# Score and maximum passes in clusters of three, in a kernel of layer norm, attention and routed experts

## The chip, the cores and the metric

The kernel runs on one core of one Trainium2 chip. The metric is the device time of one execution in microseconds (us). A core has TensorE (PE in the profile; its weight loads have a row of their own, PEld), VectorE (DVE), ScalarE (ACT), GpSimd (POOL) and SyncE (SP), each with its own in-order queue of instructions; they meet by semaphores. Transfers are issued from the queues of SyncE and ScalarE.

## What is computed

For x of 16 rows x 512 positions x 128: a layer norm without weights, then x plus two branches of the normalised x. The first is causal attention with 16 heads of width 8 and rotary positions; the second picks, for each of the 16 rows, one of eight experts by the mean over the positions, and applies its two-layer network (128 to 512 to 128, ReLU).

```python
xn = _layernorm(x, axis=-1)
x = x + _L0_attn_ref(xn, w_qkv, w_out) + _L0_ffn_ref(xn, Wr, br, W1, b1, W2, b2)

# attention: q, k with rope, scale = 8 ** -0.5
scores = jnp.einsum('bhqd,bhkd->bhqk', q, k) * scale
scores = jnp.where(causal, scores, jnp.finfo(scores.dtype).min)
out = jnp.einsum('bhqk,bhkd->bhqd', softmax(scores), v)        # then @ w_out
# experts: top1 = argmax(xn.mean(axis=1) @ Wr + br)
out = relu(xn @ W1[top1] + b1[top1]) @ W2[top1] + b2[top1]
```

## The kernel before

Each row is a pipeline of five steps, so that a step `b` (there are 20, from -3 to 16) works on rows `b+3` to `b-1` at once: layer norm, transposition and router of row `b+3`; projections and rope of row `b+2`, whose q and k are split in three bf16 parts each (`parts`), written to DRAM and loaded again as the operand stacks `q_stack` and `k_stack`; the maxima and the expert network of row `b+1`; scores, exponentials (`probs`), causal mask and products with v of row `b`; normalisation, output projection, residual and store of row `b-1`.

TensorE works through a step in 18 slots (`step` at L810). In each slot k it issues a score pass (`scores`, L643, 8 or 16 small matmuls into one of three PSUM buffers `ring_ps`), a maximum pass (`max_scores`, L671 and L680, into the next buffer), a part of the products of the probabilities where `PV_SLOT` (L103) names one (`pv`, L697, into `pv_ps`), and one misc piece (`misc`), all of which go through the one bank `misc_ps`: the four projections of q and k and the four pieces of the first expert product (each three matmuls, L715 to L717), the second expert product in four slots (L771), v (L742), the transposes of the maxima (L707) and of x (L800), the router (L807) and the output projection (L790).

Score and maximum passes go round the ring: a score pass waits for the VectorE reduction (`block_maxima`, L848) of the maximum pass two slots before, a maximum pass for the ScalarE exponential (L522) of the score pass one slot before. A misc piece waits until its predecessor has been read out of `misc_ps`: the rope products (L887), the expert bias (L976), the split of the maxima (L871 to L878) and the residual sum (L992) on VectorE, the ReLU (L553), the copies of v and xnT on ScalarE.

The other queues are written out by hand in the same slots. VectorE also has the layer norm (L933 to L946), the reciprocals (L924) and `normalise` (L928). GpSimd zeroes the masked probabilities of five groups per half (`mask_group`, L447, placed by `GROUP_SLOT`, L92), and makes `rotate`, `rest` and `last_part` of the split (L455, L460, L465), the standard deviations (L482), `w1_lo`, `xnT_lo` and the first residual sum (L492). SyncE issues in each step, strictly in this order: x of row `b+3`, the second half of the stacks of row `b+1` (`load_stack`, 12 transfers, q and k in turn), the gather of the products of row `b-1`, the maxima rows of row `b` (`load_m_rows`, L344, 6 transfers), the residual x, the parts of q and then of k of row `b+2` (`write_parts`, L318), the first half of their stacks, the maxima rows of row `b+1`, the expert of row `b+3`, and the store. The first score pass of a step and that of its second half (slot 9) wait for their maxima rows:

```python
if chunk == 0:
    pe.wait_ge(m_rows_loaded[half], loaded)
```

Of the kernel before, what the change touches and what calls it, by code (L numbers as in the profile page):

```python
# [5 lines left out]
def layernorm_attention_moe_kernel(  # L6
# [75 lines left out]
    def pieces(chunk):  # L82

        if chunk == 8:
# [7 lines left out]
    GROUP_SLOT = {1: (0, 0), 3: (0, 1), 5: (0, 2), 7: (0, 3), 8: (0, 4),  # L92
                  10: (1, 0), 12: (1, 1), 14: (1, 2), 16: (1, 3), 17: (1, 4)}
# [3 lines left out]
    def masked_after(half, group):  # L97
# [5 lines left out]
    PV_SLOT = {5: (0, 0, 0), 6: (0, 0, 1), 7: (0, 0, 2), 12: (0, 0, 3), 13: (0, 0, 4),  # L103
               14: (0, 1, 0), 15: (0, 1, 1), 17: (0, 1, 2), 0: (-1, 1, 3), 1: (-1, 1, 4)}

    FFN_SLOTS = [4, 5, 6, 7]
    FFN2_SLOTS = [8, 9, 10, 11]
# [19 lines left out]

    def projections(b, k):

        if k == 17:  # L130
            return [(3, i) for i in range(4)] if b == -3 else [(3, 0)]
        return [(2, k + 1)] if k <= 2 and b != -2 else []
# [14 lines left out]
    with ctx:  # L147
# [47 lines left out]
        br_sb = sb("br_sb", [1, E], fp32)  # L195
# [45 lines left out]
        parts_written = [sem(f"parts_written{h}") for h in range(2)]  # L241
# [47 lines left out]
        def _(sp):  # L289
# [5 lines left out]
            sp.dma_start(br_sb[:, :], br.rearrange("(a e) -> a e", a=1)).then_inc(const_loaded, 16)  # L295
# [14 lines left out]
            def write_parts(b, qk):  # L310

                split = value(sp, at(2, b, 2, qk))
                for half in range(2):
                    if qk == 0 and later(v := at(LOADS, b, 1, LOADS - 1)):
                        sp.wait_ge(stack_loaded[half], v)
                    if half == 0:
                        sp.wait_ge(part2_done, split)
                    sp.dma_start(parts_view((q_parts_dram, k_parts_dram)[qk], half),  # L318
                                 parts[64 * half:64 * half + 64, qk, :, :]).then_inc(parts_written[half], 16)

            def load_stack(b, off, half, par, last_use):


                free, written = value(sp, last_use), value(sp, at(32, b, off, 31))
                if later(free):
                    sp.wait_ge(scores_done, free)
                sp.wait_ge(parts_written[half], written)
                cols = slice(half * HALF_COLS, (half + 1) * HALF_COLS)
                for g in range(2):
                    q, k = (dram[half, 0:3 * DH, g * HALF_COLS:(g + 1) * HALF_COLS].rearrange("(c d) n -> d c n", c=3)  # L330
                            for dram in (q_parts_dram, k_parts_dram))
                    for q_part, row, n in RUNS:
                        to = slice(ROW_GROUP * g + row, ROW_GROUP * g + row + n * DH)
                        sp.dma_start(k_stack[par][to, cols], k[:, 0:n, :]).then_inc(stack_loaded[half], 16)
                        sp.dma_start(q_stack[par][to, cols],
                                     q[:, q_part:q_part + 1, :].to_broadcast([DH, n, HALF_COLS]))\
                          .then_inc(stack_loaded[half], 16)
# [39 lines left out]
            def step(b, par, has):  # L377
                if has(3) and b != -3:

                    sp.wait_ge(xnT_ps_done, at(1, b, 2, 0))  # L380
                    sp.dma_start(x_in[:, :, :], x_v[row(b, 3), :, :, :]).then_inc(x_loaded, 16)
                if has(1):
                    load_stack(b, 1, 1, 1 - par, at(SLOTS, b, -1, 17))
# [4 lines left out]
                if has(-1):  # L388
                    if later(v := at(1, b, -2, 0)):
                        sp.wait_ge(residual_done, v)  # L390
                    sp.dma_start(x_res[:, :, :], x_v[row(b, -1), :, :, :]).then_inc(res_loaded, 16)
                if has(2):
                    for qk in range(2):
                        write_parts(b, qk)
                if has(2):
# [3 lines left out]
                if has(3):  # L399
                    load_experts(b, par)  # L400
                if has(-1):
                    sp.wait_ge(out_done, at(1, b, -1, 0))
                    sp.dma_start(out_v[row(b, -1), :, :, :], out_sb[:, :, :]).then_inc(stored, 16)

# [4 lines left out]
        def _(pool):  # L409
# [42 lines left out]

            def rotate(b, qk):
# [14 lines left out]
            def step(b, par, has):  # L468
                for k in range(SLOTS):
                    if k == 1 and has(2):  # L470
                        rotate(b, 0)
                    if k == 3 and has(2):
                        rest(b, 0)
                        if b != -2:
                            rotate(b, 1)
                    if k == 5 and has(2):
                        last_part(b, 0)
                    if k == 6 and has(2) and b != -2:
                        rest(b, 1)
                    if k == 6 and has(3):  # L480
                        pool.wait_ge(var_done, at(1, b, 3, 0))
                        pool.tensor_tensor(rstd[:, :], var_eps[:, :], minus_half[:, :], ALU.pow)\  # L482
                            .then_inc(rstd_done, 1)
                    if k == 8 and has(2) and b != -2:
                        last_part(b, 1)
                    if k == 10 and has(-1):

                        pool.wait_ge(ffn_done, at(1, b, -1, 0))
                        pool.wait_ge(res_loaded, at(16, b, -1, 15))
                        if later(v := at(1, b, -2, 0)):  # L490
                            pool.wait_ge(out_done, v)
# [559 lines left out]
```

## Time and profile before

| | before |
|---|---|
| time, median of 3 runs | 666.16 us (663.98 to 666.82) |
| the profiled execution's own time | 670.81 us |
| its span | 668.8 us |
| busy: PE / DVE / ACT / POOL | 590.9 / 519.2 / 424.4 / 392.9 us |
| granted TensorE clock, mean | 0.949 of full speed |
| a full step (mean of steps 1 to 13) | 36.8 us |

The span holds the filling of the pipeline (to 72 us, in part at a lower granted clock), 14 steps with scores and maxima in full, and the emptying. In a row of the timeline the first number is the start in microseconds, the second how long the run of like instructions lasted, then engine, line, operation, output and inputs, the count, and in brackets idle time of the engine just before and what ended it.

### The profile page before, as it was taken

What the parts mean: (1) busy time and instruction counts of PE and PEld (TensorE: products, weight loads), DVE (VectorE), ACT (ScalarE), POOL (GpSimd) and SP (SyncE); (2) the same over time, 40 slices, a digit from 0 to 9 for tenths busy, and PEclk for the clock granted to TensorE, in tenths of its full rate; (3) what the DMA queues carried; (4) which work ended last, traced back from release to release, by engine and by line L of the source; (5) the groups of instructions that cost most, each with busy time, mean ns of one, the idle gap of its engine ahead of it and who ended that gap; (6) DMA issues with size and microseconds to landing.
All of it is one profiled execution on the core that took longest, in us unless ns stands there. A gap on an engine that the chain in (4) does not pass through costs nothing.

```text
span 668.8 us, 23323 instructions
## 1 busy us (share of the span) xinstructions
PE 590.9 (88%) x9056; PEld 331.5 (50%) x9056; DVE 519.2 (78%) x1089; ACT 424.4 (63%) x546; POOL 392.9 (59%) x682
## 2 busy tenths in 40 slices
PE   1378899999999999999999999999999999989861
PEld 0235455464646555554646465555546464646321
DVE  4559767888898888888888988888888888787401
ACT  1212466767767676767677676777677776766760
POOL 5332464866676674848666766748486656643460
PEclk9759589999999999999999999999999999999895
DMA  2443323445454445445454545454454545441222
GB/s 77 115 130 84 106 57 107 135 124 163 118 150 126 140 133 148 119 125 148 117 142 147 149 124 152 122 149 119 127 147 111 154 140 135 121 127 39 69 81 67
DMA packets 90886, 80.94 MB, mean 121 GB/s; under 512 B 26511, under 2 KB 74127, under 8 KB 90767
## 3 DMA queue, kind: packets, MB, share of 16 engines
q1 hardware_dynamic: 81562, 66.35, 36.8%
q10 hardware_dynamic: 9216, 13.11, 5.6%
q8 instruction: 73, 1.20, 0.8%
q14 instruction: 35, 0.28, 0.1%
HBM read 52.96 MB, written 25.69 MB: 118 GB/s over the span
## 4 chain that ended last, share of the span: by engine, by line
PE 72%; DVE 14%; ACT 5%; issue 4%; DMA 2%; SPq 1%; POOL 1%; ACTq 0%; POOLq 0%
PE pv_ps L697 20%; PE ring_ps L643 10%; PE misc_ps L771 10%; PE misc_ps L715 7%; PE ring_ps L680 7%; DVE block_max L848 6%; PE misc_ps L717 4%; PE misc_ps L716 4%; DVE rope_b L887 3%; PE misc_ps L742 3%; PE misc_ps L790 3%; PE ring_ps L671 2%; ACT hT L553 2%; ACT probs L522 2%; PE misc_ps L800 1%
## 5 line engine op out<-in xcount | busy, mean ns | idle before, releaser
L848 DVE TENSOR_REDUCE block_max<-ring_ps 128x16 f32<-128x1024 f32 x288 | 348.7, 1214 | 48.9 <-PE ring_ps L680 48.7
L522 ACT ACTIVATE probs<-ring_ps 128x1024 f32<-128x1024 f32 x288 | 293.1, 1024 | 122.0 <-PE ring_ps L643 120.7
L447 POOL TENSOR_SCALAR_AFFINE_SELECT probs<-probs 64x256 f32<-64x256 f32 x512 | 203.4, 414 | 135.6 <-ACT probs L522 111.8
L697 PE MATMUL pv_ps<-probs,v_pad 128*32 128x512 f32 (+7 forms) x2048 | 159.4, 418 | 2.9 <-POOL probs L447 1.5
L643 PE MATMUL ring_ps<-q_stack,k_stack 51*64 51x512 bf16 (+7 forms) x2048 | 119.7, 299 | 3.1 <-ACT probs L522 2.2
L680 PE MATMUL ring_ps<-k_stack,q_stack 48*64 48x512 bf16 (+7 forms) x2048 | 116.0, 289 | 0.0
L697 PEld LDWEIGHTS pv_ps<-probs,v_pad 128*32 128x32 f32 x2048 | 50.5, 109 | 74.1 <-issue 56.9
L771 PE MATMUL misc_ps<-w_sb,hT 128*128 128x128 f32 x512 | 74.1, 288 | 2.7 <-ACT hT L553 2.7
L643 PEld LDWEIGHTS ring_ps<-q_stack,k_stack 51*64 51x64 bf16 x2048 | 40.0, 105 | 70.8 <-issue 57.0
L553 ACT ACTIVATE hT<-misc_ps,b_sb 128x512 f32<-128x512 f32 x64 | 44.0, 688 | 48.2 <-PE misc_ps L717 48.2
L455 POOL TENSOR_TENSOR rope_a<-rope_a,rope_b 128x512 f32<-128x512 f32 x31 | 39.6, 1278 | 58.7 <-DVE rope_b L887 58.7
L671 PE MATMUL ring_ps<-mask 64*64 64x128 bf16 (+1 forms) x1152 | 66.4, 219 | 6.7 <-issue 2.4
L771 PEld LDWEIGHTS misc_ps<-w_sb,hT 128*128 128x128 f32 x512 | 61.9, 191 | 17.5 <-issue 10.5
L680 PEld LDWEIGHTS ring_ps<-k_stack,q_stack 48*64 48x64 bf16 x2048 | 48.8, 110 | 4.7 <-issue 0.2
L671 PEld LDWEIGHTS ring_ps<-mask 64*64 64x64 bf16 x1152 | 35.5, 107 | 30.0 <-issue 20.2
L460 POOL TENSOR_TENSOR rope_b<-rope_a,parts 128x512 f32<-128x512 f32 x31 | 36.0, 1163 | 20.2 <-ACT parts L564 18.3
L465 POOL TENSOR_TENSOR parts<-rope_b,parts 128x512 bf16<-128x512 f32 x31 | 36.0, 1161 | 12.1 <-ACT parts L564 10.0
L715 PE MATMUL misc_ps<-xnT_hi,w_rope_hi 128*128 128x512 f32 x60 | 32.3, 538 | 9.2 <-DVE rope_a L887 6.1
L715 PE MATMUL misc_ps<-xnT_hi,w_hi 128*128 128x512 f32 x64 | 33.4, 522 | 5.7 <-DVE m_rest L873 4.9
L946 DVE TENSOR_SCALAR x_in<-x_in,mean_var,rstd 128x128 f32<-128x128 f32 x64 | 20.9, 405 | 21.0 <-POOL rstd L482 21.0
L564 ACT ACTIVATE parts<-rope_a 128x512 bf16<-128x512 f32 x32 | 20.0, 626 | 20.2 <-POOL rope_a L455 20.2
L500 POOL TENSOR_TENSOR xnT_lo<-xnT,xnT_hi 128x512 fp32r<-128x512 f32 x16 | 20.5, 1280 | 19.2 <-ACT xnT_hi L614 19.1
(72 smaller groups left out, 635.9 us busy)
## 6 DMA issues: line engine op xcount, KB each, us to landing
w_sb<-in_L_ffn_W_dram SPq DMA_DIRECT2D x32, 256.0 KB, 2.9
pv_dram<-pv_sb ACTq DMA_DIRECT2D x32, 256.0 KB, 3.7
q_parts_dram<-parts SPq DMA_DIRECT2D x32, 192.0 KB, 3.1
k_parts_dram<-parts SPq DMA_DIRECT2D x32, 192.0 KB, 2.7
k_stack<-k_parts_dram SPq DMA_DIRECT2D x64, 96.0 KB
q_stack<-q_parts_dram SPq DMA_DIRECT2D x64, 96.0 KB
x_in<-in_L_attn_x_dram SPq DMA_DIRECT2D x16, 256.0 KB, 4.3
k_stack<-k_parts_dram SPq DMA_DIRECT2D x64, 64.0 KB
```

The costliest lines, as they stand in the source:

```text
L447: pool.affine_select(out=view, in_=view, compare_op=ALU.is_ge, fill=0.0, base=0, pattern=[[0, view.shape[1]], [1, KB]], channel_multiplier ...
L455: pool.tensor_tensor(rope_a[:, qk, :], rope_a[:, qk, :], rope_b[:, qk, :], ALU.add)\
L460: pool.tensor_tensor(rope_b[:, qk, :], rope_a[:, qk, :], parts[:, qk, 0, :], ALU.subtract)\
L522: nc.scalar.activation(probs[:, k % 9, :], scores_buf(k)[:, :], ACT.Exp, scale=SCALE)\
L553: nc.scalar.activation(hT[:, c, :], misc_ps[:, :], ACT.Relu, bias=b1_sb[1 - par][:, c:c + 1])\
L643: last = nc.tensor.matmul(scores_buf(k)[64 * r:64 * r + 64, BANK * g + col:BANK * g + col + S - KB * j], k_stack[par][heads, c + KB * j:c ...
L671: nc.tensor.matmul(ps[64 * r:64 * r + 64, diag[0]:diag[-1] + 1:step, :], mask[rows_g, 0, 0:KB], mask[rows_g, 1, 0:n * KB].rearrange("k (a ...
L680: last = nc.tensor.matmul(max_buf(k)[64 * r:64 * r + 64, BANK * g + col:BANK * g + col + width], q_stack[1 - par][heads, c + width - KB:c ...
L697: last = nc.tensor.matmul(pv_ps[32 * p:32 * p + 32, KB * j:S], v_pad[par][:, j, PH * half + p, :], probs[:, ch, col:col + S - KB * j], sta ...
L715: nc.tensor.matmul(ps, w_hi, xnT_hi[par][:, :], start=True, stop=False)
L771: last = nc.tensor.matmul(misc_ps[:, 128 * t:128 * t + 128], hT[:, c, 128 * t:128 * t + 128], w2_sb[1 - par][:, c, :], start=(c == 0), sto ...
L848: nc.vector.tensor_reduce(block_max[:, k // 9, k % 9, :], max_buf(k)[:, :].rearrange("q (a c) -> q a c", c=KB), AX.X, ALU.max).then_inc(bl ...
```

## The change

The 36 passes of a step keep their order and their ring of buffers. They are now issued in 12 clusters of three, (s, m, s) and (m, s, m) in turn, with one gap behind each; in a gap the misc piece comes first and the part of the products second. The misc pieces are dealt out anew: the four projections and the four W1 pieces alternate over gaps 10, 11, 0, 1, 2, 3, 4 and 8, two of the W1 pieces one step earlier; the second expert product is one group in gap 6. The transposes of the maxima and the router's product go to `pv_ps`.

Every other queue is rewritten to the gaps. `normalise` moves from VectorE to GpSimd; GpSimd's `last_part` of q moves behind `rest` of k. On SyncE, x and residual x are loaded for one row later at another place, and the stacks' first half is loaded in two goes: q parts written, q stack loaded, k parts written, k stack loaded. The layer norm's statistics are taken a step earlier, and the expert's load comes behind the store. The core of the diff:

```diff
+    def cluster(c):
+        k = 3 * (c // 2)
+        return [("s", k), ("m", k), ("s", k + 1)] if c % 2 == 0 else [("m", k + 1), ("s", k + 2), ("m", k + 2)]
-    GROUP_SLOT = {1: (0, 0), 3: (0, 1), 5: (0, 2), 7: (0, 3), 8: (0, 4),
-                  10: (1, 0), 12: (1, 1), 14: (1, 2), 16: (1, 3), 17: (1, 4)}
+    GROUP_GAP = {1: (0, 0), 2: (0, 1), 3: (0, 2), 4: (0, 3), 5: (0, 4),
+                 6: (1, 0), 8: (1, 1), 9: (1, 2), 10: (1, 3), 11: (1, 4)}
+    PV_GAP = {3: (0, 0, 0), 4: (0, 0, 1), 5: (0, 0, 2), 6: (0, 0, 3), 7: (0, 0, 4),
+              9: (0, 1, 0), 10: (0, 1, 1), 11: (0, 1, 2), 0: (-1, 1, 3), 1: (-1, 1, 4)}
...
 # SyncE, one step
             def step(b, par, has):
                 if has(1):
-                    load_stack(b, 1, 1, 1 - par, at(SLOTS, b, -1, 17))
+                    for qk in range(2):
+                        load_stack(b, 1, 1, 1 - par, at(SLOTS, b, -1, 17), qk)
                 if has(-1):
                     gather(b, -1)
                 if has(0):
                     load_m_rows(b, 0, 1, par)
+                if has(2):
+                    write_parts(b, 0)
+                    load_stack(b, 2, 0, par, at(SLOTS, b, 0, 8), 0)
+                    write_parts(b, 1)
...
                 if has(2):
-                    load_stack(b, 2, 0, par, at(SLOTS, b, 0, 8))
+                    load_stack(b, 2, 0, par, at(SLOTS, b, 0, 8), 1)
                 if has(1):
                     load_m_rows(b, 1, 0, 1 - par)
...
 # GpSimd, one step
+                for c in range(GAPS):
+                    if c == 0 and has(-1):
+                        residual(b, par)
+                    if c == 1 and has(2):
+                        rotate(b, 0)
+                    if c == 5 and has(2) and b != -2:
+                        rotate(b, 1)
+                    if c == 5 and has(3):
+                        deviations(b)
+                    if c == 6 and has(2):
+                        if b != -2:
+                            rest(b, 1)
+                        last_part(b, 0)
+                        if b != -2:
+                            last_part(b, 1)
+                    if c in GROUP_GAP and has(0):
+                        mask_group(b, *GROUP_GAP[c])
+                    if c == 3 and has(2):
+                        rest(b, 0)
+                    if c == 6 and has(2):
+                        rest_of_w1(b)
+                    if c == 8 and has(-1):
+                        normalise(b)
+                    if c == 9 and has(3):
+                        rest_of_xnT(b, par)
...
 # TensorE, the gap behind a cluster
+                if c == 8:
+                    if has(1):
+                        transpose_max(b, 1, 0)
+                    if has(3):
+                        score_experts(b)
+                    if has(2):
...
+                        ffn1(b, 2, par, 0)
+                if c == 9 and has(-1):
...
+                    project_out(b)
...
             def step(b, par, has):
-                for k in range(SLOTS):
-                    if has(0):
-                        scores(b, par, k, has)
-                    if has(1):
-                        max_scores(b, par, k, has)
-                    if k in PV_SLOT and has(PV_SLOT[k][0]):
-                        off, half, i = PV_SLOT[k]
+                for c in range(GAPS):
+                    for what, k in cluster(c):
+                        if what == "s" and has(0):
+                            scores(b, par, k, has)
+                        if what == "m" and has(1):
+                            max_scores(b, par, k, has)
+                    misc(b, par, c, has)
+                    if c in PV_GAP and has(PV_GAP[c][0]):
+                        off, half, i = PV_GAP[c]
                         pv(b, off, par if off == 0 else 1 - par, half, i)
-                    misc(b, par, k, has)
```

## Rows read from the trace of the kernel before

**Rows 1.** The page, part 1: busy time, share of the span, instructions.

```profile
PE 590.9 (88%) x9056; PEld 331.5 (50%) x9056; DVE 519.2 (78%) x1089; ACT 424.4 (63%) x546; POOL 392.9 (59%) x682
```

**Rows 2.** Timeline of TensorE: first score pass of steps 0, 1, 14, 15.

```profile
72.25 0.64 PE L643 MATMUL ring_ps<-q_stack,k_stack 51*64 51x512 bf16 x4 [0.81 <-issue]
...
113.22 0.41 PE L643 MATMUL ring_ps<-q_stack,k_stack 51*64 51x512 bf16 x4
...
591.29 0.41 PE L643 MATMUL ring_ps<-q_stack,k_stack 51*64 51x512 bf16 x4
...
624.80 0.41 PE L643 MATMUL ring_ps<-q_stack,k_stack 51*64 51x512 bf16 x4
```

**Rows 3.** Timeline of TensorE: one slot, up to the next slot's first pass.

```profile
309.79 0.41 PE L643 MATMUL ring_ps<-q_stack,k_stack 51*64 51x320 bf16 x8
310.03 0.23 PE L671 MATMUL ring_ps<-mask 64*64 64x128 bf16 x4
...
310.41 1.07 PE L697 MATMUL pv_ps<-probs,v_pad 128*32 128x448 f32 x16
311.41 0.50 PE L715 MATMUL misc_ps<-xnT_hi,w_hi 128*128 128x512 f32 x1
311.75 0.39 PE L716 MATMUL misc_ps<-xnT_lo,w_hi 128*128 128x512 f32 x1
311.98 0.40 PE L717 MATMUL misc_ps<-xnT_hi,w_lo 128*128 128x512 f32 x1
312.31 0.41 PE L643 MATMUL ring_ps<-q_stack,k_stack 51*64 51x320 bf16 x8
```

**Rows 4.** Timeline of TensorE: a slot's piece of the second expert product.

```profile
317.57 1.16 PE L771 MATMUL misc_ps<-w_sb,hT 128*128 128x128 f32 x8
318.66 0.41 PE L643 MATMUL ring_ps<-q_stack,k_stack 51*64 51x512 bf16 x4
```

**Rows 5.** Waits of TensorE: who for whom, total us, times, longest.

```profile
PE misc_ps L715 <- DVE rope_a L887: 6.1, 13, 0.5
PE misc_ps L715 <- DVE m_rest L873: 4.9, 15, 0.8
```

**Rows 6.** Timeline: a reduction and an exponential that found their engine idle.

```profile
317.69 1.23 DVE L848 TENSOR_REDUCE block_max<-ring_ps 128x16 f32<-128x1024 f32 x1 [0.39 <-PE ring_ps L680]
...
319.12 1.02 ACT L522 ACTIVATE probs<-ring_ps 128x1024 f32<-128x1024 f32 x1 [0.63 <-PE ring_ps L643]
```

**Rows 7.** Groups by line: GpSimd's residual sum and VectorE's normalise; busy us, mean ns.

```profile
L492 POOL TENSOR_TENSOR resid<-ffn,x_res 128x512 f32<-128x512 f32 x16 | 20.3, 1271 | 8.8 <-DMA x_res<-in_L_attn_x_dram 8.5
...
L928 DVE TENSOR_TENSOR numer<-numer,denom 128x512 f32<-128x512 f32 x16 | 10.8, 678 | 11.5 <-DMA denom<-pv_dram 11.5
```

**Rows 8.** Timeline of GpSimd: rotate, mask, last part, deviations.

```profile
305.22 1.27 POOL L455 TENSOR_TENSOR rope_a<-rope_a,rope_b 128x512 f32<-128x512 f32 x1
306.44 1.69 POOL L447 TENSOR_SCALAR_AFFINE_SELECT probs<-probs 64x256 f32<-64x256 f32 x4
308.27 1.16 POOL L465 TENSOR_TENSOR parts<-rope_b,parts 128x512 bf16<-128x512 f32 x1
...
312.35 1.02 POOL L482 TENSOR_TENSOR rstd<-var_eps,minus_half 128x4 f32<-128x4 f32 x1
```

**Rows 9.** Timeline of SyncE's queue: k parts, first stack load, maxima rows.

```profile
317.50 1.23 SPq L318 DMA_DIRECT2D k_parts_dram<-parts  x2
320.32 0.75 SPq L334 DMA_DIRECT2D k_stack<-k_parts_dram  x1
...
327.73 3.32 SPq L344 DMA_DIRECT2D q_stack<-m_parts  x6
```

**Rows 10.** Timeline before step 0: maxima rows issued, first score pass.

```profile
67.74 3.32 SPq L344 DMA_DIRECT2D q_stack<-m_parts  x6
...
72.22 0.16 PEld L643 LDWEIGHTS ring_ps<-q_stack,k_stack 51*64 51x64 bf16 x4 [1.50 <-issue]
```

**Rows 11.** The tile parts: its transfers' time to landing.

```profile
DMA to landing us min/median/max: 2.7/2.8/4.4
```

More of the change, by code:

```diff
@@ L691, in pv @@
                         pe.wait_ge(pv_copied, v)
+                    if half == 0:
+                        pe.wait_ge(m_split, at(8, b, 0, 5))
+                    else:
+                        if later(v := at(8, b, 1, 1)):
+                            pe.wait_ge(m_split, v)
+                        if later(v := at(1, b, 3, 0)):
+                            pe.wait_ge(route_done, v)
                 pe.wait_ge(masked, at(N_MASK, b, off, masked_after(half, i) - 1))
@@ L705, in transpose_max @@
                 pe.wait_ge(row_max_done, at(16, b, off, 8 * half + 7))
+                if later(v := at(2, b, off - 1, half)):
+                    pe.wait_ge(pv_copied, v)
                 for r in range(2):
-                    last = nc.tensor.matmul(misc_ps[32 * r:32 * r + 32, 0:KB],
+                    last = nc.tensor.matmul(pv_ps[32 * r:32 * r + 32, 0:KB],
                                             row_max[:, half, :, :].rearrange("q p i -> q (p i)"),
@@ new lines, in ffn2, with project_v @@
+            def ffn2(b, par):
+                pe.wait_ge(relu_done, at(FC, b, 1, FC - 1))
+                for t in range(TT):
+                    for c in range(FC):
+                        last = nc.tensor.matmul(misc_ps[:, 128 * t:128 * t + 128],
+                                                hT[:, c, 128 * t:128 * t + 128], w2_sb[1 - par][:, c, :],
+                                                start=(c == 0), stop=(c == FC - 1))
+                last.then_inc(ffn2_done, 1)
+            def project_v(par):
+                for j in range(NBLK):
+                    for r in range(2):
+                        last = nc.tensor.matmul(
+                            misc_ps[64 * r:64 * r + 64, KB * j:KB * j + KB],
+                            xnT[1 - par][:, KB * j:KB * j + KB],
+                            wqkv_sb[:, 2 * D:3 * D].rearrange("k (h r c) -> k h r c", r=2, c=2 * DH)[:, :, r, :],
+                            start=True, stop=True)
+                last.then_inc(v_ps_done, 1)
@@ new lines, in transpose_x, with score_experts @@
+            def transpose_x(b):
+                pe.wait_ge(xn_done, at(TT, b, 3, TT - 1))
+                for t in range(TT):
+                    last = nc.tensor.transpose(misc_ps[:, 128 * t:128 * t + 128], x_in[:, t, :], ident[:, :])
+                last.then_inc(xnT_ps_done, 1)
+            def score_experts(b):
+                if b == -3:
+                    pe.wait_ge(const_loaded, CONSTS)
+                elif b == -2:
+                    pe.wait_ge(route_done, at(1, b, 2, 0))
+                pe.wait_ge(xnT_done, at(1, b, 3, 0))
+                nc.tensor.matmul(pv_ps[ROUTE:ROUTE + 1, 0:E], x_sum[:, :], wr_sb[:, :], start=True, stop=True)\
+                  .then_inc(route_ps_done, 1)
@@ L810, in step @@
[L810 to L817 removed]
+                        pe.wait_ge(relu_done, at(FC, b, 2, 0))
+                    for i in range(4 if b == -3 else 1):
+                        project(b, 3, 1 - par, i)
@@ new lines, in misc @@
+                if c == 11 and has(2):
+                    if has(3):
+                        pe.wait_ge(rope_done, at(4, b, 3, 0))
+                    else:
+                        pe.wait_ge(out_done, at(1, b, -1, 0))
+                    ffn1(b, 2, par, 1)
+            def step(b, par, has):
+                for c in range(GAPS):
+                    for what, k in cluster(c):
[6 more added lines that the diff above has]
+                        off, half, i = PV_GAP[c]
```

504 lines of the change are left out of this document (249 added, 255 removed).

## Prediction

> **What bounds the kernel now.** First the page: TensorE is busy for 88% of the span, VectorE for 78%, ScalarE for 63%, GpSimd for 59% [rows 1]. So the question is what TensorE's row of work is made of, and that is read in its timeline. Step starts come first [rows 2]: the first score pass of step 0 starts at 72.25 us, of step 1 at 113.22, of step 14 at 591.29, of step 15 at 624.80. Thirteen full steps therefore take 478.07 us, 36.8 each; they are where a change of order counts, and what lies outside them is 72 us of filling, 41 us for step 0, 33.5 for step 14 and 44 for the end.
>
> Within a step, read distances from start to start, since a busy matmul is a pipelined one. In the slot shown [rows 3] a score pass takes 0.24 us (309.79 to 310.03), the maximum pass 0.38 up to the next group, one part of the products 1.00 (310.41 to 311.41), a split product (the three matmuls of one projection or one piece of W1) 0.90 (311.41 to 312.31). The same 512 columns take 0.23 between two matmuls of one group (311.75 to 311.98) and 0.33 when another group follows (311.98 to 312.31): a border between groups costs about 0.1 us. A slot of the second expert product takes 1.09 [rows 4]. True waits are small: 6.1 and 4.9 us in the whole run for the two largest that TensorE has within the steps [rows 5], and with the maximum passes held up by an exponential some 1.6 to 1.9 us a step. So the kernel is TensorE's order of work with little slack, and behind it stand three in-order queues (GpSimd, ScalarE, SyncE) that nearly keep pace.
>
> **The change part by part.** *Fewer borders.* The order of the 36 passes, and the ring of three buffers, stay as they are; only the places between them where other work goes in become 12 instead of 18. Groups per step go from 46 (18 pairs, 18 misc pieces, 10 parts of products) to 37 (12 clusters, 15 misc pieces, since the second expert product is one group instead of four, and 10 parts). Nine borders at 0.1 to 0.13 us are 1.0 us. Without any wait a step would then be 36.8 - 1.0 - 1.8 = 34.0 us. The two waits that the misc pieces had for one another (rope behind projection) have a whole cluster to hide under; I cost them at nothing, and keep them below where the cover is short.
>
> *A cluster against the ring.* In (m, s, m) the second maximum's buffer is free only after two VectorE reductions: it starts 0.51 us into the cluster, its reduction cannot start before the first has run (0.5 us of latency, then twice 1.15 to 1.2 [rows 6]), so the third pass of the next cluster cannot start before 2.95 us. A gap shorter than that costs the rest: the gap with the transposes of x and half a part of products is 2.06 us long, and its successor's third pass waits 0.4. Walking VectorE and ScalarE through the other gaps in the same way gives 0.1 to 0.2 at three more places, 0.4 where the fourth W1 piece waits for the rope behind the split of the maxima, and 0.4 where the first projection waits for GpSimd's xnT_lo. Together 1.7 us a step.
>
> *normalise moves from VectorE to GpSimd.* There it was 0.68 us; a GpSimd product of the same size takes 1.27 [rows 7]. It stands in gap 8 behind the mask of group (1,1), which waits for exponential 12, the first score pass of that same cluster. From the cluster's start: 0.7 us until ScalarE takes exponential 12 (it first copies the products), 1.02 for it, 0.1 hand-over, mask 1.69, normalise 1.27: done at 4.8. TensorE wants the result for the output projection at 3.4 (cluster 1.28 with its wait, transposes, router and W1 piece 1.25, next cluster 0.9). That is a wait of 1.4 us in every step, and behind it on TensorE stand the products of the second half. So TensorE's own chain becomes 34.0 + 1.7 + 1.4 = 37.1 us.
>
> *SyncE's queue.* Here I see the bound. It now writes the q parts, loads the q stack, writes the k parts, loads the k stack, and only then loads the maxima rows that the next step's first score pass needs. Its first link is GpSimd's last part of q, moved into gap 6 behind the rest of k. GpSimd's way there: exponential 7 ends 13.2 us into the step (four clusters with their gaps, 2.9, 2.4, 2.1 and 3.4 us by the pieces and waits above; 0.5 into the fifth cluster the score pass; then the rest of exponential 6 and 1.02); mask 1.69, rotate 1.27, deviations 1.02, a mask of half the size 0.9, rest and last part 1.16 each, less some 0.15 of overlap between neighbours [rows 8] bring it to 20.4 us. Then SyncE: a write lands 2.8 us after its issue (k parts issued 317.50, stack load released 320.32), the twelve stack loads take 7.4 us of issue (320.32 to 327.73), six maxima rows 3.3 [rows 9]. The one place where a score pass may have waited for those rows puts their landing at most 1.2 us behind the last issue: issues end at 71.06, the pass starts at 72.22 [rows 10]. Sum: 20.4 + 2.8 + 3.7 + 2.8 + 3.7 + 3.3 + 1.2 = 37.9, with hand-overs 38.0 us to the next step's first pass. The old order had one landing (2.8) in this chain, as q was written long before. The other moved transfers (x_in, x_res) lie inside the second landing, the store and the experts behind the maxima rows; they have slack as long as the chain is no later than this.
>
> The landing of the maxima rows is not shown by itself. Below it is bounded by nothing at all (0), above by 2.8, as the parts need; I take 1.2, which is the nearest row. The parts' landing goes from 2.7 to 4.4 [rows 11]; k's write now stands right behind six loads, so it can only be longer than alone. The Trainium skill, "DMA: Bandwidth & Descriptors", section "Anatomy of one DMA", gives a fixed cost of about 2.0 us for a transfer, on another issuing path; by it the rows would land 0.3 us later than I take, an estimate of 4 us more in all. No run here shows the landing alone.
>
> *Sum.* A step is the later of 37.1 and 38.0: 38.0, so 1.2 us more, 13 times: 15.6. The steps that fill the pipeline have the second landing too, each 0 to 2.8: 3 us for both, and 1.2 for step 0. Step 14 has no stack loads and keeps the wait for normalise: 0, give or take 2. At the end normalise lies bare: 0.6. That is 20 us. The profiled execution took 670.81 us (span 668.8), 0.7% above the median of 666.16; I set the sum on the median: 686.
>
> **The rivals.** *A, SyncE is in time* (the landing is short, or GpSimd reaches q's last part a microsecond earlier): then TensorE's 37.1 stands, 0.3 more in 13 steps, and the filling costs nothing: 670; range 662 to 674. For it: slack of this chain against TensorE's is under 1 us.
>
> *B, faster: GpSimd is quicker than its listed spans.* Place: its list between exponential 7 and normalise. If q's last part were done by 17.9 us instead of 20.4 and the product after the mask by 3.4, a step would be 34.0 + 1.5 = 35.5, which is 1.3 less, and the whole 666 - 17 - 1 = 648; 640 to 662. For it: the page calls GpSimd's spans rough, and the engine is busy for only 59%. Against it: successive operations start one span apart (305.22, 306.44, and 308.27 after 1.69) [rows 8], so the spans are its pace.
>
> *C, slower still:* the k parts land after 4.4 us, the x_in load behind them misses the layer-norm statistics in gap 10, and VectorE's queue stands there, with the reductions that free the ring: 40 us a step, over 706.
>
> First TensorE's row on the borders: a weight load sits idle 0.1 to 0.2 before a new group, as the start times say [rows 3]. The Trainium skill, "TensorE: Matmul & The Clock Gate", section "The mechanism", has weight loads pulled ahead of matmuls in flight; by it borders would cost nothing, the new order would gain nothing there, and A would be 683, B 661 (1.0 us more in 13 steps). The trace speaks against it with 0.33 against 0.23.
>
> **How the numbers follow.** Forecast 0.52, its own range 674 to 706 (a step of 37.2 to 39.6); A 0.17; B 0.24; C 0.07. Half a per cent, 3.3 us, is about what a measurement of this kernel can tell from no change. Faster by more than that is B, 0.24; A lies at its edge and gives 0.11 within and 0.06 above; slower is 0.52 + 0.06 + 0.07 = 0.65. The range 648 to 706 leaves out C and half of B. All of A lies in it.
>
> **What would show it.** In the profile after: SyncE's maxima rows for the next step issued with their end 0.5 to 1.5 us before the step's first score pass, and that pass with idle time ahead of it; TensorE waiting 1.0 to 1.6 us for numer before each output projection; reductions and exponentials back to back within clusters; the second expert product as one run of about 3.6 us (four times 1.09 less six borders). If the first score pass of a step follows the products without a gap, the SyncE chain was mis-timed; if steps come out under 36.5 us, GpSimd's list was shorter than I read it.

## The result and the profile after

The changed kernel takes 736.8 us (median of 4 runs, 729.0 to 743.4) against 665.9 (663.98 to 666.82) for the kernel before beside it: a ratio of 1.103, 95% interval 1.093 to 1.113 (the longest run was disturbed and is not in the ratio). The profiled execution took 739.3 us, its span is 737.5. Unless another run is named, "after" is the trace of that execution. Lines shift: the score pass is L680 in after, the maximum pass L708 and L717, products of the probabilities L742, the output projection L816.

First the page of after, busy time of the engines and share of the span, the line that answers to [rows 1]:

```profile
PE 595.3 (81%) x9056; PEld 337.3 (46%) x9056; DVE 537.7 (73%) x1073; ACT 422.7 (57%) x546; POOL 415.8 (56%) x698
```

TensorE is busy for 4 us more than before, in a span 69 us longer: the time went into waits. Where, the step starts tell, as in [rows 2]. Timeline of TensorE in after, the first score pass of steps 0, 1, 6, 7, 14 and 15 (in brackets the idle time ahead of it and what ended it; "issue" means that the profile names nothing):

```profile
78.40 0.64 PE L680 MATMUL ring_ps<-q_stack,k_stack 51*64 51x512 bf16 x4 [3.61 <-DMA q_stack<-m_parts]
...
119.59 0.41 PE L680 MATMUL ring_ps<-q_stack,k_stack 51*64 51x512 bf16 x4 [2.45 <-issue]
...
323.87 0.41 PE L680 MATMUL ring_ps<-q_stack,k_stack 51*64 51x512 bf16 x4 [2.35 <-issue]
...
364.96 0.41 PE L680 MATMUL ring_ps<-q_stack,k_stack 51*64 51x512 bf16 x4 [2.18 <-DMA q_stack<-m_parts]
...
650.51 0.64 PE L680 MATMUL ring_ps<-q_stack,k_stack 51*64 51x512 bf16 x4 [3.11 <-issue]
...
688.19 0.41 PE L680 MATMUL ring_ps<-q_stack,k_stack 51*64 51x512 bf16 x4
```

Steps 1 to 13 take (650.51 - 119.59) / 13 = 40.84 us each, before 36.77: 4.07 more, 52.9 in all. The filling takes 6.2 more (78.40 against 72.25), step 0 0.2, step 14 4.2 (37.7 against 33.5), the end 5.3 (49.3 against 44.0). The sum, 68.8, is the difference of the spans but for rounding. And the first score pass of steps 1 to 14, which followed the products without a gap before, now has 0.9 to 3.7 us of idle time ahead of it.

What it waits for is read backwards from 364.96. The chain crosses two engines on its way to that pass: GpSimd's last parts, then SyncE's queue (timeline of after, GpSimd and SyncE, in step 6):

```profile
345.05 2.36 POOL L497 TENSOR_TENSOR parts<-rope_b,parts 128x512 bf16<-128x512 f32 x2
...
346.28 1.32 SPq L324 DMA_DIRECT2D q_parts_dram<-parts  x2
349.13 3.90 SPq L339 DMA_DIRECT2D q_stack<-q_parts_dram  x6
353.08 1.29 SPq L324 DMA_DIRECT2D k_parts_dram<-parts  x2
354.42 0.79 SPq L398 DMA_DIRECT2D x_res<-in_L_attn_x_dram  x1
355.25 0.68 SPq L401 DMA_DIRECT2D x_in<-in_L_attn_x_dram  x1
356.56 3.86 SPq L343 DMA_DIRECT2D k_stack<-k_parts_dram  x6
360.47 3.31 SPq L350 DMA_DIRECT2D q_stack<-m_parts  x6
```

From the step's start at 323.87: q's parts are written at 22.4, 2.85 later the first load of the q stack is released, 3.95 until k's parts are written, 3.48 until their loads are released, 3.91 to the maxima rows, 3.31 to the end of their issue (363.78), 1.18 to TensorE's pass. This adds up to the step, and it does so in each of the thirteen: the last item is 1.18 to 1.23 everywhere. So the step is this chain and nothing else.

The other waits are as forecast. TensorE waits for GpSimd's product in all sixteen rows, 1.69 us in this step (forecast 1.4); the second expert product is one run, 343.09 to 346.86, 3.77 us (timeline of TensorE in after, then the waits by who waits for whom: us in total, times, longest):

```profile
343.09 3.84 PE L783 MATMUL misc_ps<-w_sb,hT 128*128 128x128 f32 x32 [0.24 <-ACT v_pad L585]
346.86 1.07 PE L742 MATMUL pv_ps<-probs,v_pad 128*32 128x320 f32 x16
...
354.99 1.13 PE L816 MATMUL misc_ps<-w_out_sb,numer 128*128 128x128 f32 x8 [1.69 <-POOL numer L483]
```

```profile
PE misc_ps L816 <- POOL numer L483: 41.5, 16, 14.0
```

One thing was not foreseen: after the wait the granted clock falls. Stretches of 2 us of after around the start of step 6: busy time of PE, PEld, DVE, ACT and POOL, then the granted clock as a share of 2.4 GHz, the DMA engines' share, GB/s:

```profile
322.00:324.00 2.00, 0.13 (x4) 0.16 (x7) 0.00 (x0) 0.00 (x0) 0.92 (x1) 1.00 0.20 53
324.00:326.00 2.00, 2.00 (x23) 0.90 (x23) 1.43 (x5) 1.68 (x2) 0.00 (x0) 0.93 0.48 112
326.00:328.00 2.00, 2.00 (x28) 0.82 (x24) 1.03 (x7) 0.26 (x1) 0.90 (x1) 0.50 0.93 252
328.00:330.00 2.00, 2.00 (x31) 1.02 (x27) 1.89 (x2) 1.03 (x1) 1.14 (x3) 0.72 0.40 115
330.00:332.00 2.00, 2.00 (x42) 1.10 (x43) 1.24 (x2) 1.52 (x3) 0.00 (x0) 1.00 0.35 98
```

TensorE idles for 2.35 us up to 323.87, runs 2 us at the full clock, then some 3 us at half of it (1.2 GHz). From the step's first pass to the second part of the products lie 6.05 us (323.87 to 329.92), where the run without this wait, below, takes 4.50: 1.55 us. In six of the thirteen steps, two of them without a fall at the start, it falls later behind TensorE's wait for the product; the chain on SyncE does not pass through that stretch.

### The profile page after: what moved, and what is told of

Read it like the earlier page. It is cut to its first block and busy times, and to the rows that moved or that the text cites. A ratio compares the mean times of both kernels' runs of the same rounds, so it can differ in the third digit from the quotient of the medians.

```text
span 737.5 us, 23346 instructions
## 1 busy us (share of the span) xinstructions
PE 595.3 (81%) x9056; PEld 337.3 (46%) x9056; DVE 537.7 (73%) x1073; ACT 422.7 (57%) x546; POOL 415.8 (56%) x698
## 5 line engine op out<-in xcount | busy, mean ns | idle before, releaser
L934 DVE TENSOR_REDUCE block_max<-ring_ps 128x16 f32<-128x1024 f32 x288 | 341.6, 1214 | 104.5 <-PE ring_ps L717 103.7
L544 ACT ACTIVATE probs<-ring_ps 128x1024 f32<-128x1024 f32 x288 | 284.2, 1025 | 206.4 <-PE ring_ps L680 204.8
L742 PE MATMUL pv_ps<-probs,v_pad 128*32 128x512 f32 (+7 forms) x2048 | 170.3, 441 | 2.7 <-POOL probs L454 2.2
L680 PE MATMUL ring_ps<-q_stack,k_stack 51*64 51x512 bf16 (+7 forms) x2048 | 119.8, 298 | 43.5 <-issue 31.0
L717 PE MATMUL ring_ps<-k_stack,q_stack 48*64 48x512 bf16 (+7 forms) x2048 | 119.1, 295 | 0.0
L680 PEld LDWEIGHTS ring_ps<-q_stack,k_stack 51*64 51x64 bf16 x2048 | 50.6, 109 | 113.1 <-issue 106.7
L742 PEld LDWEIGHTS pv_ps<-probs,v_pad 128*32 128x32 f32 x2048 | 51.9, 112 | 86.9 <-issue 69.7
L487 POOL TENSOR_TENSOR rope_a<-rope_a,rope_b 128x512 f32<-128x512 f32 x31 | 39.5, 1276 | 86.1 <-DVE rope_b L973 84.2
L708 PE MATMUL ring_ps<-mask 64*64 64x128 bf16 (+1 forms) x1152 | 68.9, 226 | 11.3 <-ACT probs L544 6.8
L577 ACT ACTIVATE hT<-misc_ps,b_sb 128x512 f32<-128x512 f32 x64 | 44.0, 687 | 35.9 <-PE misc_ps L765 32.4
L783 PE MATMUL misc_ps<-w_sb,hT 128*128 128x128 f32 x512 | 61.4, 278 | 3.1 <-ACT v_pad L585 3.0
L783 PEld LDWEIGHTS misc_ps<-w_sb,hT 128*128 128x128 f32 x512 | 58.4, 192 | 8.9 <-ACT v_pad L585 8.9
L708 PEld LDWEIGHTS ring_ps<-mask 64*64 64x64 bf16 x1152 | 35.6, 108 | 52.9 <-issue 44.2
L816 PE MATMUL misc_ps<-w_out_sb,numer 128*128 128x128 f32 x128 | 22.4, 329 | 41.5 <-POOL numer L483 41.5
L717 PEld LDWEIGHTS ring_ps<-k_stack,q_stack 48*64 48x64 bf16 x2048 | 50.0, 112 | 1.4 <-issue 0.2
L1025 DVE TENSOR_SCALAR x_in<-x_in,mean_var,rstd 128x128 f32<-128x128 f32 x64 | 49.6, 850 | 1.2 <-POOL rstd L470 1.2
L816 PEld LDWEIGHTS misc_ps<-w_out_sb,numer 128*128 128x128 f32 x128 | 19.0, 228 | 45.6 <-issue 45.6
```

Of the source, the lines that this page charges most:

```text
L544: nc.scalar.activation(probs[:, k % 9, :], scores_buf(k)[:, :], ACT.Exp, scale=SCALE)\
L577: nc.scalar.activation(hT[:, c, :], misc_ps[:, :], ACT.Relu, bias=b1_sb[par][:, c:c + 1])\
L680: last = nc.tensor.matmul(scores_buf(k)[64 * r:64 * r + 64, BANK * g + col:BANK * g + col + S - KB * j], k_stack[par][heads, c + KB * j:c ...
L708: nc.tensor.matmul(ps[64 * r:64 * r + 64, diag[0]:diag[-1] + 1:step, :], mask[rows_g, 0, 0:KB], mask[rows_g, 1, 0:n * KB].rearrange("k (a ...
L717: last = nc.tensor.matmul(max_buf(k)[64 * r:64 * r + 64, BANK * g + col:BANK * g + col + width], q_stack[1 - par][heads, c + width - KB:c ...
L742: last = nc.tensor.matmul(pv_ps[32 * p:32 * p + 32, KB * j:S], v_pad[par][:, j, PH * half + p, :], probs[:, ch, col:col + S - KB * j], sta ...
```

## The experiments

Theory S says that SyncE's chain, from GpSimd's last part of q to the maxima rows, sets the step; rival N that the product's wait does; rival K that the granted clock falls by itself. Ratios are to the kernel before, beside it on the same chip. The first four runs take one thing each out of the changed kernel.

**Write q's and k's parts together, then load both stacks.** This takes one landing out of SyncE's chain.

```diff
                     write_parts(b, 0)
-                    load_stack(b, 2, 0, par, at(SLOTS, b, 0, 8), 0)
                     write_parts(b, 1)
...
-                    load_stack(b, 2, 0, par, at(SLOTS, b, 0, 8), 1)
+                    for qk in range(2):
+                        load_stack(b, 2, 0, par, at(SLOTS, b, 0, 8), qk)
```

> The changed kernel with one thing undone on SyncE: q and k parts are written one behind the other, and only then are both stacks' first halves loaded, so that one landing of about 3 us lies in the chain to the maxima rows instead of two. Theory S (the chain on SyncE from the last part of q to the landing of the maxima rows sets the step of 40.8 us): GpSimd's last part of k is ready 23.5 us into the step, plus landing 2.9 to 3.5, twelve loads 7.6, six maxima rows 3.3, landing 1.2: 38.5 to 39, and less where the lower granted clock at the start of a step goes with the shorter wait; a step of 37.7 to 39, 690 to 712 us in all. Theory N (the wait of the output projection for normalise on GpSimd sets the step): nothing of that is touched, 730 to 743 us. Theory K (TensorE's granted clock falls at the start of a step for a reason of its own): the same, and the products there still take 1.9 us instead of 1.0.

Measured: 696.1 us (690.96 to 698.73), ratio 1.041 (1.033 to 1.049); a step takes 38.05. S holds: 2.8 us less a step, 41 us in all, for the order of two blocks of transfers.

**GpSimd makes q's last part ahead of gap 5's work**, and not in gap 6 behind the rest of k.

```diff
+                    if c == 5 and has(2):
+                        last_part(b, 0)
                     if c == 5 and has(2) and b != -2:
                         rotate(b, 1)
...
                             rest(b, 1)
-                        last_part(b, 0)
```

> The changed kernel with one thing moved on GpSimd: the last part of q goes from gap 6, behind the rest of k, to the start of gap 5. S: the last part of q is ready some 4 us earlier, 18 us into the step; q stack loaded by 24.7, k written then, landed 28.2, loaded 32.1, maxima rows issued by 35.4, landed 36.6: the chain falls under TensorE's own 37.1, so a step of 37 to 37.8 and 678 to 697 us; TensorE keeps a wait of 1.2 to 1.8 us for normalise in each step. N: 730 to 743 us. K: the step's first products still take 1.9 us, 730 to 743.

Measured: 687.5 us (686.35 to 689.06), ratio 1.031 (1.025 to 1.037); a step takes 37.45. q's parts are written 16.3 us into a step instead of 21.7, and the rows are no longer what comes last (timelines of this run, SyncE and TensorE):

```profile
370.99 3.33 SPq L350 DMA_DIRECT2D q_stack<-m_parts  x6
...
377.62 0.41 PE L681 MATMUL ring_ps<-q_stack,k_stack 51*64 51x512 bf16 x4
```

The rows' issue ends at 374.32, 3.3 us ahead of the pass, which has no idle time before it; in the two stretches of 2 us from 377 on the granted clock is 1.00, and it falls at the start of none of the thirteen steps. So K falls: the clock falls with the wait and not by itself. N falls too, as its wait is still there (41.0 us, 16 times).

What the product's wait costs here is more than its 1.69 us. In three of the thirteen steps the clock falls with it, and these take 38.5 to 38.8 us, the other full-clock steps 37.1 to 37.4 (35.9 the last). The stretch behind one of these waits, which ends at 331.15:

```profile
332.00:334.00 2.00, 2.00 (x14) 1.10 (x13) 0.69 (x1) 0.00 (x0) 1.86 (x3) 0.50 0.31 99
```

**The product in gap 7**, ahead of gap 8's mask.

```diff
-                    if c == 8 and has(-1):
-                        normalise(b)
...
+                    if c == 7 and has(-1):
+                        normalise(b)
```

> The changed kernel with normalise moved on GpSimd from gap 8, behind the mask, to gap 7, ahead of it. S: the 1.7 us wait of the output projection goes, and the step's first score pass waits so much longer for the maxima rows; a step of 40.5 to 41 still, 728 to 743 us, save some 3 at the end. N: 1.7 us less in each of 15 steps, 708 to 716 us. K: as N.

Measured: 729.4 us (724.52 to 734.61), ratio 1.096 (1.088 to 1.104); a step takes 40.31. The waits of TensorE in this run show where 26 us of wait went:

```profile
PE ring_ps L680 <- issue: 27.6, 19, 5.6
PE misc_ps L763 <- POOL xnT_lo L478: 26.4, 15, 2.7
PE misc_ps L816 <- POOL numer L483: 15.9, 2, 13.4
...
PE ring_ps L680 <- DMA q_stack<-m_parts: 12.6, 4, 4.7
```

The wait for the product is gone from all but the last rows. In its place TensorE waits for xnT_lo, 26.4 us in 15 steps (after: 6.0 in 3), and the first score pass still waits for the maxima rows. S's range holds at its low edge (its step of 40.31 lies just under S's 40.5), N falls again.

**ScalarE issues the maxima rows**, behind gap 10's exponentials, instead of SyncE behind k's loads (in the diff the first place is SyncE's step, the second ScalarE's).

```diff
-                if has(1):
-                    load_m_rows(b, 1, 0, 1 - par)
...
+                    if c == 10 and has(1):
+                        load_m_rows(b, 1, 0, 1 - par)
```

> The changed kernel with the six transfers of the maxima rows of the next step's first half issued from ScalarE's queue in gap 10 instead of SyncE's. S: the last link (3.3 us of issue) leaves the chain; the k stack is loaded 36.5 us into the step plus a landing of 1 to 2, and less with the clock: a step of 37.2 to 38.3, 682 to 703 us. The issue of six transfers may hold up the exponential behind them by up to 2 us, which the ring of the next step's first cluster would show. N: 730 to 743. K: 730 to 743.

Measured: 709.4 us (706.87 to 715.38), ratio 1.066 (1.057 to 1.074); a step takes 38.74. Faster by 27 us, but 6 us above the range. In the step that ends at 346.22 the six rows are issued from 341.66 to 344.98, behind the exponentials, and the first pass comes 1.24 later (timelines of ScalarE and TensorE):

```profile
341.66 0.56 ACTq L600 DMA_DIRECT2D q_stack<-m_parts  x1
342.25 2.73 ACTq L600 DMA_DIRECT2D q_stack<-m_parts  x5
...
346.22 0.41 PE L689 MATMUL ring_ps<-q_stack,k_stack 51*64 51x512 bf16 x4
```

So the rows still end last; only what they stand behind has changed. The miss is in their landing: in eight of the thirteen steps the pass comes 1.9 to 3.1 us behind the end of their issue, not 1.2; why is not shown.

Then the second wait. GpSimd's order in gaps 8 and 9 was mask (1,1), product, mask (1,2), xnT_lo. Theory Q: the order decides, since mask (1,2) waits for exponential 14, however early the rest is. Rivals: TensorE simply gets the product's wait back (G), or GpSimd has too much work (B, here; not the prediction's). Four versions, all with q's last part early: product early on GpSimd or back on VectorE, each with xnT_lo behind or ahead of the mask of gap 9. The edits beyond those above, the first for the two versions on VectorE, the second for those with xnT_lo first:

```diff
+            def normalise(b):
+                dve.wait_ge(recip_spread, at(16, b, -1, 15))
+                nc.vector.tensor_tensor(numer[:, :], numer[:, :], denom[:, :], ALU.mult).then_inc(attn_done, 1)
...
+                    if c == 7 and has(-1):
+                        normalise(b)
```

```diff
+                    if c == 9 and has(3):
+                        rest_of_xnT(b, par)
                     if c in GROUP_GAP and has(0):
                         mask_group(b, *GROUP_GAP[c])
...
-                    if c == 9 and has(3):
-                        rest_of_xnT(b, par)
```

> q's last part in front of gap 5 and the normalising product in gap 7, both on GpSimd. With q's last part early alone a step takes 37.45 us and TensorE waits 1.5 to 1.9 us for the product in each. Theory Q (the next thing in GpSimd's order of work then comes last: xnT_lo stands behind the mask of group (1,2), which waits for exponential 14): the wait for the product goes and one of 1.6 to 1.9 us a step for xnT_lo takes its place, step 36.9 to 37.5, time 678 to 690. Rival G (TensorE gets the whole wait back): step 35.5 to 36.0, 655 to 667.

> The kernel before this one in the list, and xnT_lo ahead of the mask in gap 9. Theory Q: both waits are gone, step 35.3 to 36.2, time 652 to 668; the SyncE chain cannot be shorter than 35.2 (q's parts are written 16.4 us into a step, the last maxima row is issued 17.6 later, 1.2 to land). Rival R (the mask of group (1,2) and the products behind it become late in turn, or GpSimd is simply full): step 36.8 or more, 676 or more.

> q's last part in front of gap 5 and the normalising product on VectorE again, behind gap 7's reductions. Theory Q (order, not load): the xnT_lo wait of 1.6 to 1.9 us appears just as with the product early on GpSimd, since the mask ahead of it waits for exponential 14 however idle GpSimd is: step 36.9 to 37.5, time 678 to 690. Rival B (GpSimd has too much work; 1.27 us a step less frees it): step 35.5 to 36.2, 655 to 668.

> The kernel before this one in the list, and xnT_lo ahead of the mask in gap 9. Theory Q: step 35.2 to 36.0, time 650 to 666, equal to the version with the product early on GpSimd within 1%. Rival B: no more than 1% under the version without this move. Rival V (VectorE's 0.68 us more delays the reductions that free the ring): slower than the version with the product on GpSimd by over 1%.

| product | xnT_lo behind the mask | xnT_lo ahead of the mask |
|---|---|---|
| GpSimd, gap 7 | 680.1 (678.44 to 682.74), ratio 1.022 (1.018 to 1.026) | 652.8 (651.44 to 656.60), ratio 0.981 (0.978 to 0.985) |
| VectorE, gap 7 | 678.8 (677.29 to 679.72), ratio 1.019 (1.016 to 1.022) | 657.5 (655.07 to 660.21), ratio 0.988 (0.984 to 0.992) |

Q's times hold in all four: taking 1.27 us a step off GpSimd gains 1.3 us of 680, the order of one operation 21 to 27 us. Some 4 us of that are the clock's, which falls with the wait for xnT_lo in three of thirteen steps of each version with xnT_lo behind, and in none with it ahead. Two sizes differ from what was expected: with the product on VectorE the wait for xnT_lo is 1.34 us in a step, not 1.6 to 1.9, and with xnT_lo ahead that version is 0.7% slower than the one on GpSimd, which is V's direction but under its 1%. TensorE's waits say the same of the order: with xnT_lo behind the mask it waits for it whether the product is on GpSimd (first line) or on VectorE (second line):

```profile
PE misc_ps L764 <- POOL xnT_lo L478: 26.8, 15, 2.7
```

```profile
PE misc_ps L758 <- POOL xnT_lo L478: 22.3, 15, 2.7
```

In the fastest version xnT_lo is done at 353.40 and its projection starts at 354.53 without a wait for it (timeline, GpSimd and TensorE):

```profile
350.08 1.73 POOL L454 TENSOR_SCALAR_AFFINE_SELECT probs<-probs 64x256 f32<-64x256 f32 x4
...
352.11 1.29 POOL L478 TENSOR_TENSOR xnT_lo<-xnT,xnT_hi 128x512 fp32r<-128x512 f32 x1 [0.29 <-ACT xnT_hi L613]
353.35 1.69 POOL L454 TENSOR_SCALAR_AFFINE_SELECT probs<-probs 64x256 f32<-64x256 f32 x4
...
354.53 0.50 PE L764 MATMUL misc_ps<-xnT_hi,w_rope_hi 128*128 128x512 f32 x1
```

Its step is 35.55 us, 1.2 under that of the kernel before, and it beats both kernels, the one before by 1.9%. In four of its thirteen steps the rows again end 1.2 us before the first pass: SyncE's chain is next.

**ScalarE writes the products one gap later.** k's parts took longer to land than alone. In after, ScalarE issues its write of the products (pv_sb) at the moment at which SyncE writes k's parts: within 0.32 us in twelve of thirteen steps, with 3.4 to 4.5 us to k's loads; in the thirteenth 0.61 earlier, with 2.92. Timeline of ScalarE's queue in after, beside SyncE's write at 353.08 shown above:

```profile
353.14 0.35 ACTq L560 DMA_DIRECT2D pv_dram<-pv_sb  x1
```

In before it came 9 us behind the write of k's parts at 317.50 [rows 9]:

```profile
326.57 0.33 ACTq L538 DMA_DIRECT2D pv_dram<-pv_sb  x1
```

```diff
-                    if c == 9 and has(0):
+                    if c == 10 and has(0):
                         write_pv(b, 0, 0)
```

> The changed kernel; ScalarE issues the write of the products (pv_sb to DRAM) in gap 10 and not in gap 9, where it falls within 0.3 us of SyncE's write of k's parts in twelve of thirteen steps. Theory M (the two writes meet, and that is why k's parts take a median of 3.6 us to land and not the 2.8 of before): landing 2.9, the chain 0.7 us shorter, a step 40.1, time about 727; if the wait at the start of a step thereby falls under what makes the granted clock fall (1.4 us of idle did not, 2.2 us did), the clock stays up and a step goes to 38.4 to 39, time 705 to 714. Rival L (k's write lands late because it stands behind six loads in SyncE's queue): landing 3.4 to 4.4 as it was, step 40.5 to 41.1, time 732 to 742.

Measured: 720.3 us (718.09 to 725.09), ratio 1.081 (1.076 to 1.087); a step takes 39.53. The pages' list of transfers (KB each, median us to landing), after and then this run:

```profile
k_parts_dram<-parts SPq DMA_DIRECT2D x32, 192.0 KB, 3.6
```

```profile
k_parts_dram<-parts SPq DMA_DIRECT2D x32, 192.0 KB, 2.8
```

M holds and L falls: with the same six loads ahead of it, k's write lands as fast as alone once the other write is elsewhere. The other runs say the same. From k's write to its loads are 3.0 to 3.2 us (means of thirteen steps) in the five with q's last part early, where ScalarE's write comes 3.6 us or more behind k's, and 3.7 in the two, product early and rows on ScalarE, where the two writes still meet. The time lies between M's two cases. The clock fell at two of the thirteen starts, after 2.32 and 1.68 us of idle, and stayed at 1.00 at the other eleven, after as much as 1.87. Stretches behind the 1.68 (pass at 552.52) and the 1.87 (593.16):

```profile
554.00:556.00 2.00, 2.00 (x18) 0.59 (x16) 1.72 (x10) 0.92 (x2) 0.20 (x1) 0.56 0.76 236
...
595.00:597.00 2.00, 2.00 (x45) 1.04 (x42) 1.96 (x11) 0.97 (x2) 0.60 (x1) 1.00 0.88 262
```

## Why the prediction was wrong

The sign, the bound and the mechanism were right: SyncE's chain, started by q's last part, sets the step, with the product's wait on TensorE under it. The time, 736.8, lies above the range (648 to 706) because the step "38.0 us to the next step's first pass" is a sum of seven terms, four of which were too short, two of them by a microsecond or more: q's last part and k's landing. By the same timeline of SyncE, as means of steps 1 to 13:

| term of the chain | predicted | after | with the products' write later |
|---|---|---|---|
| q's last part, to the write | 20.4 | 21.7 (20.6 to 22.4) | 21.1 |
| q's landing | 2.8 | 2.85 | 2.85 |
| q's six loads | 3.7 | 4.0 | 4.0 |
| k's landing | 2.8 | 3.8 (2.9 to 4.5) | 3.0 |
| k's six loads | 3.7 | 4.0 | 4.0 |
| maxima rows | 3.3 | 3.3 | 3.3 |
| landing of the rows | 1.2 | 1.2 | 1.2 |
| step | 38.0 | 40.8 | 39.5 |

- **q's last part, 1.3 us.** The walk through GpSimd's list was made at the full clock. After's steps fall in two kinds: seven that begin with 2.1 us of idle or more, after which the granted clock falls (22.2 to 22.4 us to q's write), and six with 0.9 to 1.6, where it stays up for this part of the step (20.6 to 21.5). So the chain's own lateness delays the chain. The rest is 0.2 to 1.1 us in steps at the full clock: in four of these six GpSimd waits 0.6 to 1.1 us for ScalarE's part of k ahead of the rest of k, which the walk left out. The walk's anchor, exponential 7 done at 13.2, stood there: the mask behind it starts at 13.1 to 13.4, in the seven others at 14.7 to 14.9. (The spans that the walk lists add up to 20.4 by themselves; with the 0.15 of overlap that it takes off they are 20.25.)
- **k's landing, 1.0 us.** The text took 2.8 and said that a write behind six loads "can only be longer than alone", with 4.4 as the other bound [rows 11]. Longer it was, for another reason: ScalarE's queue was not walked, and its write of the products was moved onto the same moment. That was a queue which the change moves too, from 9 us behind k's write to its side.
- **The loads, 0.3 us twice.** Twelve in 7.4 us [rows 9] were halved to 3.7; run six by six they take 3.9 to 4.0.
- **The landing of the rows** was the term with the widest bounds (0 to 2.8) and it is exact: 1.18 to 1.23 in thirteen steps, against 1.2 from [rows 10]. The Trainium skill ("DMA: Bandwidth & Descriptors", "Anatomy of one DMA") gives a fixed cost of about 2.0 us for transfers that GpSimd issues. These are issued by SyncE, and the pass starts 1.7 us, not 2.0, behind the start of the last one's issue.
- **Outside the thirteen steps** 15.9 us were lost, where the prediction had 4.8. The filling has the same chain twice, and cost 6.2 instead of 3. Step 14 begins with 3.11 us of idle and runs its first 6 us at half the clock (its mean is 0.87), where "0, give or take 2" was said: the price is 4.2, the product's wait of 1.68 among it. At the end "normalise lies bare: 0.6" missed that the row before the last has the mask ahead of the product as well: TensorE waits 4.24 us there. For the last row the product did cost what was said: 14.03 us of idle ahead of the projection, 13.55 before.
- **TensorE's own chain came out right, in part by luck.** 34.0 + 1.7 of small waits + 1.4 for the product was 37.1 (rival A); with SyncE out of the way it is 37.45. Without the product's wait 35.7 was implied; the fastest version has 35.55. Two terms were off against each other. The waits of before are 1.28 us a step, not 1.8: TensorE is busy for 461.43 of the 478.07 us of steps 1 to 13 (first line below, before). In the fastest version (second line) it is busy for 446.25 of 462.12 us, 34.33 a step where 34.0 was said, and its waits are 1.22 where 1.7 was said. In the run of 37.45 the small waits are 1.1 a step, the wait for the product 1.7 where 1.4 was said, and the clock that falls with it costs 0.4.

```profile
113.22:591.29 478.07, 461.43 (x7350) 261.03 (x7349) 410.11 (x854) 342.09 (x439) 313.91 (x544) 1.00 0.48 135
```

```profile
109.54:571.66 462.12, 446.25 (x7353) 260.23 (x7349) 412.67 (x837) 341.02 (x439) 332.58 (x557) 1.00 0.49 139
```

- **The saving at the borders** stands in these lines: at the full clock in both, TensorE's busy time of a step falls from 35.49 to 34.33 us, 1.2 where 1.0 was said. That all of it is borders was not tried alone. By the Trainium skill's rule that weight loads are pulled ahead ("TensorE: Matmul & The Clock Gate", "The mechanism"), it would have been nothing.
- **The product's 1.4 was not to be had alone:** with the product early, xnT_lo waits behind the next mask, and TensorE for it 1.73 us.
- **Rival C** named 40 us a step and a landing of 4.4, but by another way: VectorE's statistics wait for x_in for 4.8 us in three waits of the whole run, and that is not what made the step. **Rival B** fell: q's last part is written at 20.6 us at the earliest, not 17.9, so GpSimd's spans are its pace.
- **From step to time.** Set on a median of 666, the prediction's 38.0 gave 686; the runs with steps of 38.05 and 37.45 took 696 and 687. So by the true step the sum would have come out near 723, and most of the rest is what lies outside the steps.

## What to carry to other kernels

When a change moves transfers, walk every queue that issues them through the new order, ScalarE's included, and see which writes now start at the same moment; a landing measured alone is a lower bound. When a chain is found to be the bound, ask what its lateness does to the engines that feed it: an idle TensorE can lose its clock, and then the chain starts later as well. And when one wait on an in-order engine is removed, read the next operation in its queue before counting the gain: here one operation put ahead of a mask was worth 21 to 27 us, and taking away a wait of 41 us in all gained 7 to 9 alone.

## What the runs showed of the hardware

**The clock falls behind a wait, or late in it.** At the full clock up to the wait, and mostly for up to 2 us behind it, TensorE then ran at half of it for some 3 us in the middle of busy work. In after this followed the seven waits of 2.1 to 3.7 us at the starts of steps 1 to 13, from 0.4 to 1.9 us behind their ends, and none of the six of 0.9 to 1.6; at the start of step 14 the clock fell 0.5 us before the wait of 3.11 was over. It also followed six of the thirteen waits for the product in these steps, all of 1.7 us, and with q's last part early three of thirteen. These and the 1.68 and 1.87 of the last run, told above, show that the length of one wait alone does not decide it. In before and in the fastest version the granted clock is 1.00 through all thirteen steps, as the two lines on TensorE's own chain show.

**VectorE beside GpSimd.** The layer norm's scaling takes twice as long in after as before. Groups by line: busy us, mean ns of one; first before, then after, then the run with q's last part early:

```profile
L946 DVE TENSOR_SCALAR x_in<-x_in,mean_var,rstd 128x128 f32<-128x128 f32 x64 | 20.9, 405 | 21.0 <-POOL rstd L482 21.0
```

```profile
L1025 DVE TENSOR_SCALAR x_in<-x_in,mean_var,rstd 128x128 f32<-128x128 f32 x64 | 49.6, 850 | 1.2 <-POOL rstd L470 1.2
```

```profile
L1026 DVE TENSOR_SCALAR x_in<-x_in,mean_var,rstd 128x128 f32<-128x128 f32 x64 | 31.3, 567 | 1.2 <-POOL rstd L470 1.2
```

In the step shown, the four run from 344.45 for 3.40 us in after, while GpSimd does its rest and both last parts. With one last part less beside them they take 567 ns. The Trainium skill ("SBUF — State Buffer", "Who interferes with whom") says that such an operation of VectorE can hold the port pair that it shares with GpSimd, and that one then blocks the other; the durations agree. That it is the port was not tried by itself. No wait of TensorE in the thirteen steps goes back to that tile: it waits for it only twice, while the pipeline fills, for 15.4 us (before 18.4).
